# GpSimd's duties in an attention step put in another order, with three smaller moves

**Profile.** The page is one execution under the profiler, slowest core; times in us unless marked ns, Lnnn a source line. Parts: engine busy times, 40 slices in busy tenths (PEclk is TensorE's granted clock), DMA queues, the critical chain, the costliest instruction groups (busy, mean ns, idle before and its releaser), DMA issues.

```text
span 786.8 us, 18112 instructions
## 1 busy us (share of the span) xinstructions
PE 716.0 (91%) x6488; PEld 590.9 (75%) x6488; DVE 603.4 (77%) x2011; ACT 407.4 (52%) x814; POOL 400.9 (51%) x696
## 2 busy tenths in 40 slices
PE   3778989976899999999999999988889999999997
PEld 2667878876767777776677777766578899899896
DVE  4989989987799898999989898987155665565553
ACT  2634553443567776666676666665633324343421
POOL 4669989986165554667755444454522202222200
PEclk9889999998999999999999999999999999999999
DMA  9511212103423333322233333220000000000001
GB/s 303 163 40 54 68 55 68 41 15 98 144 80 97 100 101 97 88 60 79 79 100 99 100 93 83 65 70 2 2 1 27 28 27 1 27 27 27 28 18 37
DMA packets 49362, 53.02 MB, mean 67 GB/s; under 512 B 5985, under 2 KB 46841, under 8 KB 49273
## 3 DMA queue, kind: packets, MB, share of 16 engines
q1 hardware_dynamic: 48697, 51.77, 22.6%
q10 hardware_dynamic: 576, 0.10, 0.1%
HBM read 17.78 MB, written 5.24 MB: 29 GB/s over the span
## 4 chain that ended last, share of the span: by engine, by line
PE 80%; DVE 10%; issue 5%; ACT 3%; POOL 1%; DMA 1%; SPq 0%; DVEq 0%; ACTq 0%
PE psum L109 16%; PE psum L110 15%; PE psum L111 15%; PE psum L768 6%; PE psum L1474 4%; PE psum L1464 3%; PE psum L1428 3%; PE psum L1463 3%; PE psum L1363 2%; PE psum L1356 2%; PE psum L1418 2%; PE psum L1478 2%; PE psum L1437 2%; DVE psum L1250 1%; PE psum L1482 1%
## 5 line engine op out<-in xcount | busy, mean ns | idle before, releaser
L1577 POOL TENSOR_SCALAR_AFFINE_SELECT prob<-prob 128x256 f32<-128x256 f32 x256 | 97.4, 407 | 56.1 <-ACT prob L1145 54.0
L1145 ACT ACTIVATE prob<-psum 128x448 f32<-128x448 f32 x256 | 118.1, 547 | 4.1 <-PE psum L1464 3.5
L1728 ACT ACTIVATE ff_g<-psum,b_gelu 128x512 f32<-128x512 f32 x72 | 49.4, 688 | 114.1 <-PE psum L111 113.0
L1250 DVE CUSTOM_DVE_ANT_0 psum<-psum,mask_m 128x256 f32<-128x256 f32 x256 | 102.6, 463 | 2.2 <-PE psum L1428 1.1
L1733 DVE TENSOR_SCALAR ff_g_hi<-ff_g 128x512 fp32r<-128x512 f32 x72 | 32.9, 457 | 87.0 <-ACT ff_g L1728 87.0
L1061 POOL TENSOR_TENSOR parts<-rest,parts 128x576 bf16<-128x576 f32 x30 | 38.5, 1282 | 97.8 <-ACT parts L1057 97.8
L109 PE MATMUL psum<-w_dn_hi,ff_g_hi 128*128 128x256 f32 x288 | 81.4, 283 | 2.6 <-DVE ff_g_lo L1735 2.6
L110 PE MATMUL psum<-w_dn_lo,ff_g_hi 128*128 128x256 f32 x288 | 81.0, 281 | 0.0
L111 PE MATMUL psum<-w_dn_hi,ff_g_lo 128*128 128x256 f32 x288 | 80.5, 280 | 0.0
L1250 DVE CUSTOM_DVE_ANT_0 psum<-psum,mask_q 128x128 f32<-128x128 f32 x256 | 67.7, 327 | 7.2 <-PE psum L1418 7.2
L1250 DVE DVE_READ_ACCUMULATOR2_ANT nmax<- 128x1 f32 x512 | 72.3, 141 | 0.0
(11 more groups left out here) (230 smaller groups left out, 2170.8 us busy)
## 6 DMA issues: line engine op xcount, KB each, us to landing
q_st<-parts SPq DMA_DIRECT2D x96, 144.0 KB, 2.6
k_st<-parts SPq DMA_DIRECT2D x96, 144.0 KB, 2.6
x_raw<-in_x SPq DMA_DIRECT2D x16, 256.0 KB, 2.7
xt_raw<-in_xt SPq DMA_DIRECT2D x16, 256.0 KB, 2.7
out_h<-ff_out SPq DMA_DIRECT2D x16, 256.0 KB, 2.4
v_rep<-v_txt_dram SPq DMA_DIRECT2D x16, 128.0 KB
fold_up<-in_w_exp SPq DMA_DIRECT2D x1, 1028.0 KB, 9.7
fold_dn<-in_w_con SPq DMA_DIRECT2D x1, 1024.0 KB, 12.3
```

Of the source, the lines that this page charges most:

```text
L1145: act.activation(prob[:, i % HSLOTS], k.psum[:, SCORE_BANKS[i % 3], 0:W_KT1 + S], ACT.Exp).then_inc(s["exp_done"], 1)
L1250: return dve.tensor_tensor_reduce(scores, scores, mask, -1.0, KEEP, ALU.add, ALU.min, out)
L1577: pool.affine_select(out=v, in_=v, compare_op=ALU.is_ge, fill=0.0, base=0, pattern=[[0, 2], [1, P]], channel_multiplier=-1).then_inc(s["se ...
L1728: act.activation(g[:, c % 2], k.psum[:, XU[b.parity][c % 2]], ACT.Gelu, bias=k.b_gelu[:, c:c + 1]).then_inc(s["g_ready"], 1)
```

**Old kernel.**

| what | us |
|---|---|
| median of 3 runs (lowest to highest) | 787.67 (785.62 to 790.34) |
| profiled execution, and its span | 788.81, span 786.8 |
| busy over the span: PE, DVE, ACT, POOL | 716.0, 603.4, 407.4, 400.9 |
| PE busy in 260 to 300 us, and in 300 to 340 us | 39.32 of 40, 38.02 of 40 |
| DVE busy in the same two stretches | 36.29, 36.09 |
| POOL: one mask of a head; one low part (128x576) | 0.407; 1.282 |
| POOL: two pieces and then the bias on h, in one step | 340.08 to 345.22 |
| POOL: idle before the first low part of a plain step | 8.07 |

**Reference program.**

```python
h = jnp.concatenate([h, txt], axis=1)
h = h + _L0_attn_ref(_layernorm(h, axis=-1), ...)
# in _L0_attn_ref
q, k, v = (split_heads(x @ W + b) for W, b in ...)
scores = jnp.einsum('bhqd,bhkd->bhqk', q, k) / math.sqrt(hd)
scores = jnp.where(causal[None, None], scores, -10000.0)
probs = jax.nn.softmax(scores, axis=-1)
ctx = jnp.einsum('bhqk,bhkd->bhqd', probs, v)
return ctx @ Wo + bo
```

**Modification.**

- GpSimd adds the bias to h only after the turned tokens of batch i-1 have their low part (`xnT_lo`). The two weight pieces come right behind that addition, in the steps in which batches 4 to 7 leave, and no longer at the end of the steps of their exponentials. The moments come ahead of the 16 masks and not between the eighth and the ninth. The second low part comes ahead of the ninth mask and not ahead of the fifth.
- VectorE adds the text's residual ahead of the image's. It has a semaphore of its own, `txt_summed`, and the text rows' scores wait for that and no longer for `h_done`.
- At the end of token mixing, ScalarE makes the middle parts of batch 0, and VectorE writes the low part of batch 1's turned tokens between batch 0's two low parts.

```diff
             if turn.is_step(BATCH + 3):
+                k.attend_first["round_middle"](act, 0)
                 k.attend_second["round_xt"](act)
+                k.attend_first["round_middle"](act, 1)
...
             if turn.is_step(BATCH + 3):
-                k.attend_first["split"](dve)
-                k.attend_second["rest_xt"](dve)
+                k.attend_first["split"](dve, k.attend_second["rest_xt"])
...
-            own = k.h_all[:, b.n * 2:b.n * 2 + 2]
-            last = dve.tensor_tensor(own, k.psum[:, OUT_BANK].rearrange("p (t d) -> p t d", t=2), own, ALU.add)
             if b.n % 4 == 3:
                 own = k.txt[:, b.n // 4]
-                last = dve.tensor_tensor(own, k.psum[:, out_txt_bank(b), 0:D], own, ALU.add)
-            last.then_inc(k.h_done, 1)
+                dve.tensor_tensor(own, k.psum[:, out_txt_bank(b), 0:D], own, ALU.add).then_inc(s["txt_summed"], 1)
+            own = k.h_all[:, b.n * 2:b.n * 2 + 2]
+            dve.tensor_tensor(own, k.psum[:, OUT_BANK].rearrange("p (t d) -> p t d", t=2), own, ALU.add).then_inc(k.h_done, 1)
...
                 if g == 0 and b.n % 4 == 1:
-                    wait_since(pe, k.h_done, b.n - 1)
+                    wait_since(pe, s["txt_summed"], (b.n - 1) // 4)
...
                 own = k.h_all[:, b.n * 2:b.n * 2 + 2]
                 pool.wait_ge(s["xn_ready"], b.n + 1)
+                pool.wait_ge(s["xnT_lo"], min(b.n + 4, BATCH))
                 pool.tensor_tensor(own, own, k.rows[:, ATT_BO].unsqueeze(1).broadcast_to([P, 2, D]),
                                    ALU.add).then_inc(s["hb_ready"], 1)
+                if 4 <= b.n < 8:
+                    for i in range(2):
+                        k.split_piece(pool, 2 * (b.n - 4) + i)
...
-            if next_b and next_b.n > 1 and not turn.batch(3):
+            if next_b and next_b.n > 1:
                 moments(pool, next_b)
...
                 for h in range(NH):
-                    if h == 4 and own_b:
+                    if h == NH // 2 and own_b:
                         split_low(pool, own_b, 1)
-                    if h == NH // 2 and next_b and not starts(next_b):
-                        moments(pool, next_b)
...
                 if max_b:
                     put_v_txt(pool, max_b)
-                if 4 <= b.n < 8:
-                    for i in range(2):
-                        k.split_piece(pool, 2 * (b.n - 4) + i)
...
-    def split(dve, b):
+    def split(dve, b, between):
 
         leave_rest(dve, b, 0)
-        split_middle(dve, b, 0)
         leave_rest(dve, b, 1)
         split_low(dve, b, 0)
-        split_middle(dve, b, 1)
+        between(dve)
         split_low(dve, b, 1)
```

More of the change, by code:

```diff
@@ L883, in attend @@
              "txt_spread head_set seen keep_done ctx_ps ctx_u_done o1_ps rsum_ready ctxn_ready ctxT_ps ctxT_hi ctxT_lo o_ps hb_ready "
-             "masks_set ones_set ones_in st_ready mv_ready ve_ready rstd_ready rn_ready").split()
+             "txt_summed masks_set ones_set ones_in st_ready mv_ready ve_ready rstd_ready rn_ready").split()
     s = {n: sem("att_" + n) for n in names}
@@ L1049, in leave_rest @@
         last.then_inc(s["rest_h"], 1)
-    def split_middle(dve, b, x):
-        dve.wait_ge(s["rest_h"], b.n * 2 + (x + 1))
-        dve.tensor_copy(parts[:, 1, x], rest[:, x].rearrange("p a q -> p (a q)")).then_inc(s["part_m"], 1)
     def round_middle(act, b, x):
@@ L1600, in for_batch @@
                 "rest_xt": lambda dve: rest_xt(dve, b), "project_qk": lambda pe, x: project_qk(pe, b, x),
-                "leave_high": lambda act, x: leave_high(act, b, x), "split": lambda dve: split(dve, b)}
+                "leave_high": lambda act, x: leave_high(act, b, x), "split": lambda dve, between: split(dve, b, between),
+                "round_middle": lambda act, x: round_middle(act, b, x)}
     k.attend_first, k.attend_second = for_batch(Batch(0)), for_batch(Batch(1))
```

**Forecast.** PE was taken to bound a plain attention step at 21.89 us. Pieces 4.0, text's sum 1.1, start 0.4 and GpSimd's order some 0.5 us sum to 6.0 us less: 781.7 us, range 778.3 to 786.0.

**Outcome.** The kernel now needs 0.79% less time.

The changed kernel takes 781.91 us (median of 9 runs, 779.48 to 785.12) against 787.98 us (9 runs, 785.62 to 790.34). The ratio is 0.9921, with a 95% interval of 0.9904 to 0.9938: 6.1 us less. The execution with the profile is the slowest of the nine, 785.12 us with a span of 783.4 us, so its span alone understates the gain. The attention's steps are compared in the traces, the whole kernel in the timings.

A forecast was written before the change was run, and what follows sets the result against it.

The forecast's parts named there:

- Pieces behind the tokens' low part: Attention, four steps with weight pieces: moving them recovers most of 1.16 us each, about 1.0 us, 4.0 us in all.
- The prediction's comparison of VectorE's first small operation: Maxima preparation, line 1279: the operation takes 1.12 us with pieces against 0.41 without, in the chain of waits.
- The deduction for VectorE's statistics: Steps with pieces: a little off the 1.16 us where GpSimd now overlaps the statistics, leaving about 1.0 us.
- Text's sum first: Three text steps: PE begins its text scores sooner by about 0.42 us of idleness, 1.1 us in all.
- Moments, masks and low parts in a new order: GpSimd in plain steps: moments fit idle time, masks 5 to 8 come sooner; 0 to 0.1 us each, some 0.5.
- the collision that the same prediction had named: Attention's four steps with pieces: GpSimd splits weight pieces while VectorE prepares the maxima, costing 1.16 us each.
- Handover: Start of attention: two casts leave VectorE, but ScalarE's middle parts must wait for its normalisation; about 0.4 us left.
- The other side: GpSimd behind the low part delays VectorE's statistics and q and k rests: 0.6 us in 13 steps, giving 790.

**Why the prediction was right.**

**The main cause.** GpSimd's work on SBUF, the weight pieces above all, ran just when VectorE had five small operations in the chain of waits, and three of these, with two SBUF operands, stood still until GpSimd's operation was over (1.11, 0.34 and 1.08 us instead of 0.17, 0.21 and 0.21). The three lost 1.94 us by it, and the step, in which the tokens' low part and TensorE's projection of q and k come behind them, was 1.16 us longer than one without pieces (23.05 against 21.89). With the pieces alone moved behind the tokens' low part the kernel took 784.64 us against 788.31, and the three steps with pieces and no text projection fell from between 23.04 and 23.08 us to 21.89. The Trainium skill, "SBUF — State Buffer", section "SBUF: two separate sides", has the rule: VectorE and GpSimd share a pair of ports, held for a whole instruction, and a VectorE operation with two SBUF inputs needs it when GpSimd reads SBUF. By that rule, the trace agrees: the ends of the two engines' operations lie within 0.07 us of each other.

**The sum.** It was predicted that 6.0 us would go, to 781.7; 6.1 went, to 781.91. The terms were not all of the right size, and they do not add up as the prediction had them: that the sum came within 0.1 us was in part luck. In the traces the pieces gave 0.7 us more than was put down for them, and the new order next to nothing on top of them where 0.5 us was put down.

- *Pieces behind the tokens' low part, 1.0 us in each of four steps, 4.0 us.* Moved alone they gave 4.70 us in the attention's 14 steps and 3.7 us in the timing (ratio 0.9920 to 0.9968). Per step it was 1.15 to 1.19 us in three, and 0.80 in the one with text plus 0.39 in the text step behind it. The prediction's comparison of VectorE's first small operation, 1.12 us against 0.41 without pieces, was right in its direction, but the 0.41 us were themselves a wait for GpSimd's addition of the bias: left alone it takes 0.17 us. The deduction for VectorE's statistics, which GpSimd now overlaps, was needless: beside the pieces these took 0.73 us, as they had without. They read one SBUF operand.
- *Text's sum first, 0.42 us in three steps, 1.1 us.* Alone it gave 0.46 us in each of three steps, 1.35 us, and 1.75 us in the timing (ratio 0.9963 to 0.9995). The mechanism and the size held.
- *Moments, masks and low parts in a new order, 0 to 0.1 us in every plain step, 0.5 us in all.* This step failed. Plain steps gained nothing (21.90 us before and after); the first step gained 0.38 us and the one from batch 13 to 14 lost as much. The order alone still made the kernel 2.35 us shorter, since in the four steps with pieces GpSimd came to wait 0.75 to 1.07 us for the load of the text values ahead of the pieces. The pieces so began later against VectorE, and in each of the four steps one of their subtractions caught a small operation for its whole length (1.09 to 1.13 us), not two: 0.53 to 0.67 us a step. That the wait for the load is what shifted them is read from the traces; no run took it away. The prediction took GpSimd's order as a matter of its own slack and did not ask what it would do to the collision that the same prediction had named.
- *Handover, 0.4 us.* TensorE's projection began 1.13 us sooner (184.53 instead of 185.66) and the first turned maxima 1.47 us sooner. In the timing 0.6 us is left, with an interval that includes no gain (0.9981 to 1.0003), so the 0.4 us is neither shown nor refuted. On VectorE the two casts are gone (0.49 and 1.51 us), and the two low parts, beside GpSimd's operations, fell from 1.54 and 1.70 us to 1.36 and 1.22.

**Why the sum held all the same.** The pieces moved alone, the order alone and the text's sum first alone shorten the attention by 4.70, 2.48 and 1.35 us, 8.53 in all, while the whole change shortens it by 6.17. The missing 2.36 us are, but for 0.02, the collisions that two of the parts remove: the order alone takes 0.59, 0.53, 0.67 and 0.59 us off the four steps with pieces, and with the pieces moved they are gone anyway. With the pieces alone put back into the changed kernel, the attention was only 1.85 us longer and the kernel took 783.35 us against 788.31 for the kernel before, as the new order still spares part of the collision. So the order's gain that had been missed is nearly all contained in the pieces' gain that had been counted.

**The other side.** It was feared that GpSimd, now behind the tokens' low part, would hold up VectorE's statistics and the rests of q and k. It did not: the reciprocals, the context's normalisation, the statistics and the rests of q and k have at most one tensor operand in SBUF each (the rests a bias per partition besides), and all kept their lengths.

**What stays open.** The handover's 1.47 us in the trace are not found again in the timing in full. How many of them the handover itself gave is open, since TensorE's granted clock differs there from one profiled execution to the next: it is 0.50 of full speed from 185 to 191 us before the change, and back at 1.00 from 188 with the handover alone changed. Five kernels with the old handover have the first turned maxima at 208.70 to 209.57 us, so that 0.60 to 1.47 us can be read from the traces. In the one profiled execution of the changed kernel the clock fell a second time (0.63 from 192 to 196 us), and the first turned maxima came 1.05 us later than before the change; one execution does not say how often that happens. The order also makes the step from batch 13 to 14 longer by 0.37 us, and no run changed that step alone.

**What to carry to other kernels.**

Where two engines stall each other, look at which of their operations lie side by side and not only at how busy they are: GpSimd was busy for half of the span, and still the place of eight weight pieces was worth 4.70 us. Put its SBUF work beside operations of VectorE that read PSUM and at most one tensor in SBUF, and tie it there with a wait, since an order that only happens to avoid the collision (0.5 us a step here) shifts with the next change. The gains of parts that remove the same collision must not be added: ask for each what is left of its gain once the other is in.

**What the runs showed of the hardware.**

- A VectorE operation of 16 or 48 elements per partition with two SBUF operands took up to 1.13 us beside an operation of GpSimd, instead of 0.17 to 0.21, and ended within 0.07 us of it. GpSimd's operation could have one operand (a 0.62 us copy) or two.
- Casts of 48 elements from SBUF to SBUF took 0.20 us beside the same operations, in every kernel. Large casts are not safe by that: at the handover, one of 576 elements took 1.51 us beside GpSimd's operations on 512 elements, and the one before it, beside an operation on 2 elements, 0.49.
- Behind 1.26 us without a matmul, TensorE's granted clock was 0.62 on average from 523 to 527 us in the changed kernel's profiled execution, and stayed at 1.00 behind the same idleness in the kernel before; the step there took 21.39 us and not 19.84. What tells the two apart is not shown.
